# Token choice of the first mixture layer: `or` with a pointer operand, bias rows computed earlier on GpSimd and written by ScalarE, filling matmuls placed between the layer's products

## The chip, the core and the metric

The kernel runs on one core of a Trainium2 chip. Its engines are TensorE (PE in the profile, with its weight loads as PEld), VectorE (DVE), ScalarE (ACT), GpSimd (POOL) and the DMA queue of SyncE (SP). They run side by side and wait for one another through semaphores. The metric is the time of one execution on the device in microseconds, as the median of several runs.

## The reference, cut to what matters

Four pairs of a cross attention (a0 to a3) and a mixture layer (f0 to f3) run one after another on x, which is 4 batches of 512 tokens of 128 numbers. The change lies in f0 and in the preparation of a1, which is done while f0 runs. In f0 each expert chooses its 256 best tokens of each batch:

```python
gate_scores = softmax(x @ w_gate_w + w_gate_b, axis=-1)
_, top_idx = top_k(gate_scores, 2)
masked = gate_scores * one_hot(top_idx, 8).sum(axis=-2)
route = masked / (masked.sum(axis=0, keepdims=True) + 1e-6) * 4
_, seq_ids = top_k(transpose(route, (2, 0, 1)), 256)   # 8 experts x 4 batches
h = gelu(x[seq_ids] @ W1 + b1); o = h @ W2 + b2        # added back to the chosen tokens
...
# a1, 16 heads of 8 numbers, 77 keys, with biases bq, bk, bv, bo
logits = (x @ Wq.T + bq) @ (ctx @ Wk.T + bk).T / sqrt(8) + mask * -1e9
```

## The kernel before, in words

The program is written out by hand: every engine has one list of instructions in a fixed order, and a semaphore stands between any two engines.

**Token choice (`dve_f0`).** The 32 rows (4 batches by 8 experts) of 512 route values are laid out as RT on 32 partitions. The 256th largest value of each row is found bit by bit from the highest bit down in 31 steps (the loop from L1761), all on VectorE and each step dependent on the one before. A step has four instructions: L1763 sets the next bit with an `or` of `th` and a column of `bits` (32x1, a TENSOR_TENSOR), L1765 counts the values not below it (32x512 with an accumulator), L1767 and L1769 keep or drop the bit (32x1, TENSOR_SCALAR with a pointer operand). Behind the loop L1772 to L1778 settle ties and write the 0/1 rows `selb`. L1778 releases TensorE by `r0["sel"]`.

**The products (`pe_f0`).** The hidden layer of all tokens stands ready in `work`. TensorE spreads `selb` over the hidden rows (`spread`, L1662), VectorE multiplies (L1786), ScalarE rounds to bf16 (L1700), VectorE takes the rest (L1790), and TensorE multiplies with W2 (`down`, L1673 to L1677: four passes of 128 tokens for each batch, a pass being eight matmuls of 128 columns of which the last two, L1676 and L1677, have 32 rows of weights). VectorE adds the result to x (L1795) and the norm of the next attention begins: `pe_norm` (L299) in front of the last `down`, then ScalarE (L317, L319) and GpSimd (L286).

**Filling matmuls (`pe_keep_clock`).** L308 multiplies a tile of ones with itself into bank 4, which nobody reads: 4 behind each head in `pe_prep`, and 100 in front of the wait for `selb`.

**Preparation of a1.** ScalarE (`act_prep`) and GpSimd (`pool_prep1`) split the products of the keys into bf16 parts (L578, L583, L664), then the values (L590, L672 to L679). The bias row `bqf` (32 x 308) comes last: ScalarE copies it from PSUM (L593), GpSimd computes on it (L685 to L690) and writes it out for each head into rows 96 to 127 of the selection tiles `selq` (L693, four instructions of 32x1232). The last of these raises `m1["chain"]` to 7. GpSimd's next norm and TensorE's a1 wait for that.

After f0 TensorE begins a1 with twelve steps of products (L733, L735, L737), each followed by a maximum on VectorE (L747).

Of the kernel before, what the change touches and what calls it, by code (L numbers as in the profile page):

```python
# [5 lines left out]
ALU = mybir.AluOpType  # L6
# [6 lines left out]
B = 4  # L13
S = 512
QT = S // 128
# [54 lines left out]
def build(nc, A, out):  # L70
    with ExitStack() as ctx:
# [87 lines left out]
        seld = V[:, 1860:2476].bitcast(BF16)  # L159
        mpart = [V[0:128 if i == 0 else KC, 2476 + 256 * i:2732 + 256 * i].bitcast(BF16) for i in range(3)]  # L160
        negm = V[0:KC, 3244:3756]
        selq = [attn[:, b, 128:744].bitcast(BF16) for b in range(B)]

        crow = sb("crow", [KC, B, D])
        cxf = sb("cxf", [128, KA])
# [136 lines left out]

        turned = [0]

        def pe_keep_clock(pe, n):

            for _ in range(n):
                nc.tensor.matmul(bank(4), ones[:, 0:128], ones[:], start=True, stop=True)  # L308

        def act_norm(act, m):  # L310
            act.wait_ge(N["tp"], m["n"] + 1)
# [243 lines left out]
        def act_prep(act, l):  # L555
            if l == 1:
                act.wait_ge(m1["up"], 1)
                act.wait_ge(m1["pr"], 1)
                nc.scalar.activation(uws, bank(7, 32), ACT.Copy, scale=SC[1])
                nc.scalar.activation(uwq[:, 96:112], bank(7, 16, off=16), ACT.Copy, scale=SC[1])  # L560
                nc.scalar.activation(uwq[:, 112:128], bank(7, 16, off=16), ACT.Copy, scale=SC[1]).then_inc(m1["us"], 1)
            for g in range(NH[l] // 4):
                act.wait_ge(R["gp"], GB[l] + g + 1)
                o = bank(g % 2)
                hi = nc.scalar.activation(Gh[:, 4 * g:4 * g + 4, :], o.rearrange("p (h d) -> p h d", h=4), ACT.Copy, scale=SC[l])
                if l == 1:
                    if g >= 2:
                        act.wait_ge(R["gl"], GB[l] + g - 1)
                    hi = nc.scalar.activation(full[g % 2], o, ACT.Copy, scale=SC[l])
                hi.then_inc(R["gh"], 1)  # L570
            if l == 1:
                act.wait_ge(m1["us"], 1)
            for h in range(NH[l]):
                act.wait_ge(R["mp"], HB[l] + h + 1)
                o = bank(2 + h % 2, KA)
                ob = o.rearrange("p (b k) -> p b k", b=B)
                if l == 1:
                    nc.scalar.activation(Mh[:, :, h, :], ob, ACT.Identity, bias=uws[:, h:h + 1])  # L578
                    if h < 2:
                        act.wait_ge(R["gl"], GB[l] + 4)  # L580
                    else:
                        act.wait_ge(R["ml"], HB[l] + h - 1)
                    nc.scalar.activation(full[h % 2][:, 0:KA], o, ACT.Identity, bias=uws[:, h:h + 1]).then_inc(R["mh"], 1)  # L583
                else:
                    nc.scalar.activation(Mh[:, :, h, :], ob, ACT.Copy).then_inc(R["mh"], 1)
            if l == 1:
                act.wait_ge(R["ml"], HB[l] + 16)
                for i in range(2):
                    act.wait_ge(R["vp"], VB_[l] + 2 * i + 2)
                    nc.scalar.activation(full[i][:, 0:16 * NSEG], bank(5 + i, 16 * NSEG), ACT.Copy).then_inc(R["vc"], 1)  # L590
                act.wait_ge(m1["bq"], 1)
                act.wait_ge(m1["pr"], 3)
                nc.scalar.activation(bqf, ps[96:128, 7 * BANK:7 * BANK + KA], ACT.Copy).then_inc(m1["bqf"], 1)  # L593
            if l == 0:
                act.wait_ge(R["vm"], l + 1)
                for n, (b, c, w, dst) in enumerate(v_steps(l)):
                    act.wait_ge(R["vp"], VB_[l] + n + 1)
                    src = bank(5 + n % 2, w, KC).rearrange("p (h d) -> p h d", d=DIM[l])
                    nc.scalar.activation(dst[0], src, ACT.Copy).then_inc(R["vh"], 1)
# [30 lines left out]
        def pool_prep1(pool):  # L630
# [31 lines left out]
            for h in range(16):  # L662
                pool.wait_ge(R["mh"], HB[l] + h + 1)
                nc.gpsimd.tensor_tensor(Ml[:, :, h, :], full[h % 2][:, 0:KA].rearrange("p (b k) -> p b k", b=B), Mh[:, :, h, :],  # L664
                                        ALU.subtract).then_inc(R["ml"], 1)

            n = 2
            for i in range(2):
                vf = full[i][:, 0:16 * NSEG].rearrange("p (b s d) -> p b s d", b=2, d=8)
# [7 lines left out]
                nc.gpsimd.tensor_copy(vh, vf).then_inc(m1["mm"], 1)  # L677
                pool.wait_ge(m1["mm"], 3 * i + 3)
                nc.gpsimd.tensor_tensor(vl_, vf, vh, ALU.subtract).then_inc(R["ve"], 2)  # L679

            pool.wait_ge(R["ve"], VB_[1] + B)
            pool.wait_ge(m1["bqf"], 1)
            pool.wait_ge(m1["sd"], 16 * B)
            qa, qb = [delta[96:128, 16 + i:17 + i].to_broadcast([32, KA]) for i in range(2)]
            nc.gpsimd.tensor_copy(bq1, bqf).then_inc(m1["bqf"], 1)  # L685
            pool.wait_ge(m1["bqf"], 2)
            nc.gpsimd.tensor_tensor(bq1, bq1, qb, ALU.mult)
            nc.gpsimd.tensor_tensor(bqf, bqf, qa, ALU.mult).then_inc(m1["bqf"], 1)
            pool.wait_ge(m1["bqf"], 3)
            nc.gpsimd.tensor_tensor(bqf, bqf, bq1, ALU.add).then_inc(m1["bqf"], 1)  # L690
            pool.wait_ge(m1["bqf"], 4)
            for b in range(B):
                last = nc.gpsimd.tensor_tensor(selq[b][96:128, :].rearrange("p (h k) -> p h k", h=16),  # L693
                                               bqf[:, b * KC:(b + 1) * KC].unsqueeze(1).to_broadcast([32, 16, KC]),
                                               delta[96:128, 0:16].unsqueeze(2).to_broadcast([32, 16, KC]), ALU.mult)
            last.then_inc(m1["chain"], 1)


        GROUPS = [(0, 6), (6, 6), (12, 4)]
# [931 lines left out]
        def pe_f0(pe):  # L1631
            s = F[0]
            pe.wait_ge(fsp["lo"], B * STAGES_PER_BATCH + 1)
            pe_norm0(pe, norm_of(1, B - 1))
            pe_router0(pe, B - 1)
            for b in range(B):
                for g in range(2):
                    if b:
                        pe.wait_ge(s["g"], 2 * b + g - 1)
                    o = bank(g)  # L1640
                    wh, wl = fw(0, 8 + 128 * g, 128), fw(0, 8 + 128 * g, 128, fl)
                    nc.tensor.matmul(o, wh, xh[:, b, :], start=True, stop=False)
                    nc.tensor.matmul(o, wh, xl[:, b, :], start=False, stop=False)
                    nc.tensor.matmul(o, wl, xh[:, b, :], start=False, stop=True).then_inc(s["h"], 1)

            for q in range(QT):
                pe.wait_ge(r0["rte"], q + 1)
                last = nc.tensor.transpose(bank(4, 128, 32, off=128 * q), msr[:, q, :], identf[:])
            last.then_inc(r0["rt"], 1)
            pe.wait_ge(s["g"], 8)  # L1650
            pe_prep(pe, 1)
            pe_keep_clock(pe, 100)
            pe.wait_ge(r0["sel"], 1)
            pe.wait_ge(m1["bqf"], 1)
            pe.wait_ge(R["mh"], HB[1] + 16)
            pe.wait_ge(R["vc"], 2)

            def spread(b):
                for g in range(2):
                    if b >= 2:  # L1660
                        pe.wait_ge(r0d["hs"], 2 * (b - 2) + g + 1)
                    nc.tensor.matmul(bank(2 * (b % 2) + g), expd[:, b, g, :], selb, start=True, stop=True).then_inc(r0d["sb"], 1)  # L1662

            def down(b):
                pe.wait_ge(r0d["kl"], b + 1)
                if b >= 2:
                    pe.wait_ge(done, s["first"] + b - 1)
                for q in range(QT):
                    o = bank(4 + b % 2, 128, off=128 * q)
                    for g in range(2):  # L1670
                        kh, kl_ = [part[b][:, g, 128 * q:128 * q + 128] for part in (kept_h, kept_l)]
                        wh, wl = [fw("x", 256 + 128 * g, 128, part) for part in (fh, fl)]
                        nc.tensor.matmul(o, kh, wh, start=g == 0, stop=False)  # L1673
                        nc.tensor.matmul(o, kh, wl, start=False, stop=False)
                        nc.tensor.matmul(o, kl_, wh, start=False, stop=False)
                    nc.tensor.matmul(o, selb[:, 128 * q:128 * q + 128], b2s[:, 0, b, :], start=False, stop=False)  # L1676
                    last = nc.tensor.matmul(o, selb[:, 128 * q:128 * q + 128], b2s[:, 1, b, :], start=False, stop=True)  # L1677
                last.then_inc(r0d["o"], 1)

            spread(0)  # L1680
            spread(1)
            for b in range(B):
                if b + 2 < B:
                    spread(b + 2)
                down(b)
                if b == 2:
                    pe_norm(pe, norm_of(2, 0))
# [37 lines left out]
        def dve_f0(dve):  # L1725
# [34 lines left out]
            dve.wait_ge(in_c, 16 * 11)  # L1760
            for i in range(BITS):  # L1761
                n = 4 * i
                nc.vector.tensor_tensor(thi[:, 1:2], thi[:, 0:1], bits[:, i:i + 1], ALU.bitwise_or).then_inc(r0["lp"], 1)  # L1763
                dve.wait_ge(r0["lp"], n + 1)
                nc.vector.tensor_scalar(junk, RT, th[:, 1:2], None, ALU.is_ge, ALU.add, accum_out=th[:, 2:3]).then_inc(r0["lp"], 1)  # L1765
                dve.wait_ge(r0["lp"], n + 2)
# [914 lines left out]
```

## Time and profile before

| | |
|---|---|
| median of 3 runs | 1372.34 us (1368.47, 1372.34, 1372.52) |
| the profiled execution | 1371.43 us, of which the span is 1369.6 us |
| PE / PEld busy | 1133.0 / 711.4 us (83% / 52%) |
| DVE busy | 871.9 us (64%) |
| ACT busy | 717.6 us (52%) |
| POOL busy | 641.0 us (47%) |
| mean granted TensorE clock | 0.912 |

No engine is busy throughout. Which engine sets the pace changes from stage to stage, so the whole-span shares say little of one stage; the stretch from 432 to 523 us, in which the changed lines run, has to be read by itself. The granted clock is given as a share of 2.4 GHz: 1.00 is 2.4 GHz and 0.50 is 1.2 GHz.

### The profile page before, as it was taken

What the parts mean: (1) busy time and instruction counts of PE and PEld (TensorE: products, weight loads), DVE (VectorE), ACT (ScalarE), POOL (GpSimd) and SP (SyncE); (2) the same over time, 40 slices, a digit from 0 to 9 for tenths busy, and PEclk for the clock granted to TensorE, in tenths of its full rate; (3) what the DMA queues carried; (4) which work ended last, traced back from release to release, by engine and by line L of the source; (5) the groups of instructions that cost most, each with busy time, mean ns of one, the idle gap of its engine ahead of it and who ended that gap; (6) DMA issues with size and microseconds to landing.
All of it is one profiled execution on the core that took longest, in us unless ns stands there. A gap on an engine that the chain in (4) does not pass through costs nothing.

```text
span 1369.6 us, 25794 instructions
## 1 busy us (share of the span) xinstructions
PE 1133.0 (83%) x9924; PEld 711.4 (52%) x9924; DVE 871.9 (64%) x2253; ACT 717.6 (52%) x1442; POOL 641.0 (47%) x644
## 2 busy tenths in 40 slices
PE   4578989989997998987999867768888878888766
PEld 2235555655654544544666634435554446656666
DVE  3667666777447964554678744458778854564497
ACT  2256656667774313344445344546776745555355
POOL 2145665656774723444222234524454644454266
PEclk9599999999997969999899978979999979999888
DMA  5000000000003000000000000010000000000000
GB/s 177 1 1 28 15 14 15 15 20 22 28 2 76 2 0 1 1 1 1 14 1 1 1 1 1 1 31 1 1 1 1 1 1 1 1 1 2 1 9 25
DMA packets 9350, 17.76 MB, mean 13 GB/s; under 512 B 5005, under 2 KB 5731, under 8 KB 8893
## 3 DMA queue, kind: packets, MB, share of 16 engines
q1 hardware_dynamic: 9228, 16.12, 4.1%
q8 instruction: 79, 1.29, 0.4%
q14 instruction: 43, 0.34, 0.1%
HBM read 14.52 MB, written 1.05 MB: 11 GB/s over the span
## 4 chain that ended last, share of the span: by engine, by line
PE 56%; DVE 26%; POOL 8%; ACT 4%; issue 4%; SPq 1%; DMA 0%; POOLq 0%; DVEq 0%; ACTq 0%
POOL P L1025 4%; DVE xn L266 3%; PE ps L989 3%; DVE mx L747 3%; PE ps L1845 3%; PE ps L2002 3%; PE ps L1991 2%; PE ps L1992 2%; DVE mx L1183 2%; PE ps L1993 2%; DVE work L1765 2%; PE ps L1174 2%; PE ps L1245 2%; POOL rstd L282 2%; PE ps L1248 2%
## 5 line engine op out<-in xcount | busy, mean ns | idle before, releaser
L1025 POOL TENSOR_TENSOR P<-P 128x512 bf16<-128x512 f32 (+1 forms) x304 | 352.8, 1176 | 313.7 <-ACT P L1010 312.6
L1007 ACT ACTIVATE P<-ps 128x512 bf16<-128x512 f32 (+1 forms) x272 | 162.0, 596 | 99.4 <-PE ps L1248 31.3
L1010 ACT ACTIVATE P<-ps 128x512 f32<-128x512 f32 (+1 forms) x272 | 161.7, 594 | 31.3 <-POOL P L1025 31.3
L1183 DVE TENSOR_REDUCE mx<-ps 128x1 f32<-128x589 f32 x128 | 96.9, 767 | 78.4 <-PE ps L1177 76.8
L747 DVE TENSOR_REDUCE mx<-ps 128x6 f32<-128x462 f32 x144 | 80.0, 580 | 76.4 <-PE ps L733 41.1
L266 DVE TENSOR_SCALAR xn<-x,mv,rstd 128x128 f32<-128x128 f32 x128 | 69.9, 607 | 24.9 <-POOL rstd L282 24.7
L2201 POOL TENSOR_SCALAR work<-work 128x512 f32<-128x512 f32 x36 | 35.0, 972 | 96.1 <-DVE work L2159 96.1
L2239 PE MATMUL ps<-fh,xh 128*128 128x128 bf16 x256 | 50.2, 235 | 15.8 <-DVE x L2368 12.8
L1174 PE MATMUL ps<-work,xh 128*128 128x512 bf16 x128 | 51.9, 409 | 11.5 <-DVE mx L1183 10.6
L2082 ACT ACTIVATE work<-ps,cols 128x512 f32<-128x512 f32 x72 | 47.4, 688 | 21.1 <-PE ps L1993 20.6
L844 PE MATMUL ps<-V,P 128*128 128x27 bf16 (+2 forms) x320 | 32.6, 175 | 30.4 <-POOL P L1025 30.2
L1991 PE MATMUL ps<-xh,fh 128*128 128x512 bf16 x144 | 56.9, 395 | 0.0
L1992 PE MATMUL ps<-xl,fh 128*128 128x512 bf16 x144 | 56.7, 394 | 0.0
L1993 PE MATMUL ps<-xh,fl 128*128 128x512 bf16 x144 | 56.3, 391 | 0.0
L1900 ACT ACTIVATE work<-ps 128x512 f32<-128x512 f32 x48 | 28.3, 597 | 52.2 <-PE ps L1838 52.2
L1845 PE MATMUL ps<-pw,work 128*128 128x128 f32 x384 | 51.0, 277 | 5.1 <-DVE work L1941 5.1
L280 POOL TENSOR_TENSOR veps<-mv,epst 128x4 f32<-128x4 f32 x40 | 8.0, 201 | 98.5 <-DVE mv L256 98.5
L733 PE MATMUL ps<-Mh,xh 128*128 128x462 bf16 x144 | 47.5, 363 | 7.2 <-DVE mx L747 6.4
L1845 PEld LDWEIGHTS ps<-pw,work 128*128 128x128 f32 x384 | 48.1, 191 | 9.8 <-DVE work L1941 6.1
L286 POOL TENSOR_TENSOR xl<-xt,xh 128x512 bf16<-128x512 f32 x32 | 37.4, 1167 | 33.7 <-ACT xh L319 33.6
L1265 PE MATMUL ps<-V,P 128*128 128x65 bf16 (+1 forms) x384 | 45.0, 194 | 7.7 <-POOL P L1025 7.6
L1245 PE MATMUL ps<-xh,work 128*128 128x512 bf16 x128 | 49.2, 384 | 2.6 <-ACT P L1010 1.8
(438 smaller groups left out, 3828.5 us busy)
## 6 DMA issues: line engine op xcount, KB each, us to landing
work<-in_fw SPq DMA_DIRECT2D x12, 439.0 KB, 3.4
pw<-in_pw SPq DMA_DIRECT2D x1, 3008.0 KB, 11.3
attn<-in_selB SPq DMA_DIRECT2D x4, 308.0 KB, 3.7
x<-in_x SPq DMA_DIRECT2D x1, 1024.0 KB, 5.5
attn<-in_g SPq DMA_DIRECT2D x1, 1024.0 KB
out_x<-x SPq DMA_DIRECT2D x4, 256.0 KB, 2.1
attn<-in_g SPq DMA_DIRECT2D x1, 512.0 KB
V<-in_selA SPq DMA_DIRECT2D x1, 308.0 KB, 3.0
```

The source lines that it names most:

```text
L266: last = nc.vector.tensor_scalar(xn[:, j, :], src[:, j, :], mv[:, j, 0:1], rstd[:, j:j + 1], ALU.subtract, ALU.mult)
L747: nc.vector.tensor_reduce(mx[:, q, h0:h0 + n], bank(j % 2, n * KC).rearrange("p (h k) -> p h k", h=n), AX, ALU.max).then_inc(s["mx"], 1)
L1007: nc.scalar.activation(Ph[n % 3][0:rows, :], src, ACT.Exp, **kw)
L1010: nc.scalar.activation(Pf[n % 2][0:rows, :], src, ACT.Exp, **kw).then_inc(s["ex"], 1)
L1025: nc.gpsimd.tensor_tensor(Pl[n % 3][0:rows, :], Pf[n % 2][0:rows, :], Ph[n % 3][0:rows, :], ALU.subtract).then_inc(s["pl"], 1)
L1174: nc.tensor.matmul(bank(pair), xq, MX[:, h % 2, :], start=True, stop=True)
L1183: nc.vector.tensor_reduce(mx[:, q, h:h + 1], ps[:, p:p + 512 + KC], AX, ALU.max).then_inc(L[0]["mx"], 1)
L1245: nc.tensor.matmul(o, mh, xh[:, b, :], start=True, stop=False)
L1845: last = nc.tensor.matmul(bank(5 + u % 2, 128, off=128 * q), hb[8 + u % 2][:, 128 * q:128 * q + 128], wdown(u), start=True, stop=True)
L1991: nc.tensor.matmul(o, wh, xh[:, b, :], start=True, stop=False)
L1992: nc.tensor.matmul(o, wh, xl[:, b, :], start=False, stop=False)
L1993: nc.tensor.matmul(o, wl, xh[:, b, :], start=False, stop=True).then_inc(s["h"], 1)
```

## The change

Four edits:

- L1763 becomes a TENSOR_SCALAR: the column of `bits` is its pointer operand and no longer its second tensor.
- GpSimd computes the bias row (before L685 to L690) directly behind the heads and in front of the values (before L672 to L679).
- The selection rows are written by ScalarE in 16 activations of 32x308, one for each head, with the head's column of `delta` as scale; the four GpSimd instructions of L693 are gone.
- 78 instead of 100 filling matmuls stand in front of the wait for `selb`, and 32 new ones (into bank 6) stand among the products: 3 behind the first four spreads, 7 in front of the first `down`, 2 in front of each other `down`, and 1 behind each of the 16 passes.

```diff
+        selqs = attn[:, :, 128:744].bitcast(BF16)
+        selq = [selqs[:, b, :] for b in range(B)]
...
-        def pe_keep_clock(pe, n):
+        def pe_keep_clock(pe, n, spare=4):
 
             for _ in range(n):
-                nc.tensor.matmul(bank(4), ones[:, 0:128], ones[:], start=True, stop=True)
+                nc.tensor.matmul(bank(spare), ones[:, 0:128], ones[:], start=True, stop=True)
...
                 nc.scalar.activation(bqf, ps[96:128, 7 * BANK:7 * BANK + KA], ACT.Copy).then_inc(m1["bqf"], 1)
+                act.wait_ge(m1["bqf"], 4)
+                for h in range(16):
+                    last = nc.scalar.activation(selqs[96:128, :, h * KC:(h + 1) * KC], bqf.rearrange("p (b k) -> p b k", b=B),
+                                                ACT.Copy, scale=delta[96:128, h:h + 1])
+                last.then_inc(m1["chain"], 1)
...
-            for b in range(B):
-                last = nc.gpsimd.tensor_tensor(selq[b][96:128, :].rearrange("p (h k) -> p h k", h=16),
-                                               bqf[:, b * KC:(b + 1) * KC].unsqueeze(1).to_broadcast([32, 16, KC]),
-                                               delta[96:128, 0:16].unsqueeze(2).to_broadcast([32, 16, KC]), ALU.mult)
-            last.then_inc(m1["chain"], 1)
...
-            pe_keep_clock(pe, 100)
+            pe_keep_clock(pe, 78)
             pe.wait_ge(r0["sel"], 1)
...
-                last.then_inc(r0d["o"], 1)
+                    if q == QT - 1:
+                        last.then_inc(r0d["o"], 1)
+                    pe_keep_clock(pe, 1, 6)
 
             spread(0)
             spread(1)
+            pe_keep_clock(pe, 3, 6)
             for b in range(B):
                 if b + 2 < B:
                     spread(b + 2)
+                pe_keep_clock(pe, 2 if b else 7, 6)
                 down(b)
...
-                nc.vector.tensor_tensor(thi[:, 1:2], thi[:, 0:1], bits[:, i:i + 1], ALU.bitwise_or).then_inc(r0["lp"], 1)
+                nc.vector.tensor_scalar(thi[:, 1:2], thi[:, 0:1], bits[:, i:i + 1], None, ALU.bitwise_or).then_inc(r0["lp"], 1)
```

TensorE's order at the end of the preparation, before; `ps<-ones` are the filling matmuls, `expd` the spreads, `fh`, `fl` and `b2s` the parts of the products:

```order
L431 MATMUL ps<-ctxT,P 128x308
L432 MATMUL ps<-cxf,P 128x308
L308 MATMUL ps<-ones 128x512 x100
L1662 MATMUL ps<-P,expd 128x512 x6
L1673 MATMUL ps<-fh,work 128x128
L1674 MATMUL ps<-fl,work 128x128
L1675 MATMUL ps<-fh,work 128x128
L1673 MATMUL ps<-fh,work 128x128
L1674 MATMUL ps<-fl,work 128x128
L1675 MATMUL ps<-fh,work 128x128
L1676 MATMUL ps<-b2s,P 128x128
L1677 MATMUL ps<-b2s,P 128x128
```

The same place in the changed kernel, whose lines are numbered anew:

```order
L309 MATMUL ps<-ones 128x512 x78
L1661 MATMUL ps<-P,expd 128x512 x4
L309 MATMUL ps<-ones 128x512 x3
L1661 MATMUL ps<-P,expd 128x512 x2
L309 MATMUL ps<-ones 128x512 x7
L1672 MATMUL ps<-fh,work 128x128
L1673 MATMUL ps<-fl,work 128x128
L1674 MATMUL ps<-fh,work 128x128
L1672 MATMUL ps<-fh,work 128x128
L1673 MATMUL ps<-fl,work 128x128
L1674 MATMUL ps<-fh,work 128x128
L1675 MATMUL ps<-b2s,P 128x128
L1676 MATMUL ps<-b2s,P 128x128
L309 MATMUL ps<-ones 128x512
```

The fillers in front shrink by 22, and 10 stand in the first gaps, with one more at the end of each pass.

GpSimd's order behind the last head, before, with the values (`bvx`, `rmask`, V) first and the bias row (`cxl`, `cxf`, then `attn`) last:

```order
L664 TENSOR_TENSOR Ml<-P,Mh 128x4x77
L672 TENSOR_TENSOR aT<-aT,bvx 128x400
L674 TENSOR_TENSOR aT<-aT,rmask 128x400
L677 CAST V<-aT 128x50x8
L679 TENSOR_TENSOR V<-aT,V 128x50x8
L672 TENSOR_TENSOR P<-P,bvx 128x400
L674 TENSOR_TENSOR P<-P,rmask 128x400
L677 CAST V<-P 128x50x8
L679 TENSOR_TENSOR V<-P,V 128x50x8
L685 CAST cxl<-cxf 32x308
L687 TENSOR_TENSOR cxl<-cxl,delta 32x308
```

The same place in the changed kernel:

```order
L670 TENSOR_TENSOR Ml<-P,Mh 128x4x77
L676 CAST cxl<-cxf 32x308
L678 TENSOR_TENSOR cxl<-cxl,delta 32x308
L679 TENSOR_TENSOR cxf<-cxf,delta 32x308
L681 TENSOR_TENSOR cxf<-cxf,cxl 32x308
L688 TENSOR_TENSOR aT<-aT,bvx 128x400
L690 TENSOR_TENSOR aT<-aT,rmask 128x400
L693 CAST V<-aT 128x50x8
L695 TENSOR_TENSOR V<-aT,V 128x50x8
```

The bias row has moved in front of the values, and the four writes to `attn` have left GpSimd; ScalarE has them as `L597 ACTIVATE attn<-cxf,delta 32x4x77 x16` between L594 (before L593) and its four L1703 (before L1700).

## Rows read from the trace of the kernel before

**Rows 1.** The chain of waits from 432 to 523 us, by line.
```profile
by line: DVE work L1765 25.6%; DVE th L1763 12.3%; DVE th L1767 7.2%; DVE th L1769 7.2%; PE ps L1673 5.7%; PE ps L737 4.7%; issue 3.9%; PE ps L1676 3.8%; PE ps L1675 3.7%; PE ps L1674 3.7%; PE ps L733 3.1%; DVE work L1786 2.7%; DVE mx L747 
```
**Rows 2.** Groups, 432.3 to 484 us: line, operation, shapes, count | busy, mean ns.
```profile
L1765 DVE TENSOR_SCALAR_CACHE_REDUCE work<-work,th 32x512 f32<-32x512 f32 x31 | 22.7, 733 | 1.1
L1763 DVE TENSOR_TENSOR th<-th,bits 32x1 int32<-32x1 int32 x31 | 10.9, 350 | 1.1
L1769 DVE TENSOR_SCALAR th<-th 32x1 f32<-32x1 f32 x31 | 6.2, 201 | 1.1
```
**Rows 3.** Single lines, all of them: ns shortest/median/longest, first and last start.
```profile
L1763 DVE TENSOR_TENSOR th<-th,bits x31: 147/149/1902, 432.4 to 480.9; 32x1 int32<-32x1 int32 x31
...
L1769 DVE TENSOR_SCALAR th<-th x31: 201/201/203, 433.6 to 482.9; 32x1 f32<-32x1 f32 x31
...
L266 DVE TENSOR_SCALAR xn<-x,mv,rstd x128: 330/342/1436, 34.7 to 1299.2; 128x128 f32<-128x128 f32 x128
```
**Rows 4.** Timeline of DVE: start, us, instruction [idle before].
```profile
475.48 1.90 DVE L1763 TENSOR_TENSOR th<-th,bits 32x1 int32<-32x1 int32 x1
...
478.66 0.93 DVE L1763 TENSOR_TENSOR th<-th,bits 32x1 int32<-32x1 int32 x1
...
487.28 0.41 DVE L1778 CAST P<-aT 32x512 bf16<-32x512 f32 x1
```
**Rows 5.** Timeline of POOL.
```profile
465.00 1.03 POOL L672 TENSOR_TENSOR aT<-aT,bvx 128x400 f32<-128x400 f32 x1 [2.69 <-ACT P L590]
...
472.31 0.44 POOL L685 CAST cxl<-cxf 32x308 bf16<-32x308 f32 x1
...
475.11 8.92 POOL L693 TENSOR_TENSOR attn<-cxf,delta 32x1232 bf16<-32x1232 f32 x4
```
**Rows 6.** Single lines on ACT that touch cxf, as in rows 3.
```profile
L2472 ACT ACTIVATE cxh<-cxf x1: 459/459/459, 15.7 to 15.7; 128x308 bf16<-128x308 f32 x1
...
L593 ACT ACTIVATE cxf<-ps x1: 420/420/420, 465.8 to 465.8; 32x308 f32<-32x308 f32 x1
```
**Rows 7.** Timeline of PE; rows that start together are merged.
```profile
481.63 5.78 PE L308 MATMUL ps<-ones 128*128 128x512 bf16 x26
...
487.75 1.03 PE L1662 MATMUL ps<-P,expd 32*128 32x512 bf16 x4 [0.35 <-DVE P L1778]
...
491.94 0.29 PE L1673 MATMUL ps<-fh,work 128*128 128x128 bf16 x1 [1.96 <-DVE work L1790]
...
492.44 0.31 PE L1675 MATMUL ps<-fh,work 128*128 128x128 bf16 x1
492.69 0.28 PE L1676 MATMUL ps<-b2s,P 32*128 32x128 bf16 x1
...
493.01 0.29 PE L1673 MATMUL ps<-fh,work 128*128 128x128 bf16 x1
...
510.89 0.56 PE L733 MATMUL ps<-Mh,xh 128*128 128x462 bf16 x1
```
**Rows 8.** Windows: stretch, length, busy (count) of PE, PEld, DVE, ACT, POOL; clock.
```profile
484.00:490.50 6.50, 5.21 (x22) 1.84 (x20) 5.78 (x10) 0.94 (x1) 0.03 (x1) 1.00 0.00 0
490.50:492.00 1.50, 0.07 (x1) 0.07 (x2) 1.40 (x3) 1.18 (x2) 0.00 (x0) 0.56 0.00 0
492.00:511.00 19.00, 19.00 (x135) 12.00 (x136) 10.18 (x24) 3.34 (x4) 2.39 (x3) 0.50 0.00 1
511.00:514.50 3.50, 3.50 (x11) 1.40 (x11) 1.64 (x3) 0.00 (x0) 0.00 (x0) 0.50 0.00 0
```
**Rows 9.** Timeline of PE in the last layer, at clock 1.00.
```profile
1296.08 0.22 PE L2239 MATMUL ps<-fh,xh 128*128 128x128 bf16 x1
...
1296.25 0.22 PE L2239 MATMUL ps<-fh,xh 128*128 128x128 bf16 x1
```
**Rows 10.** Timeline of DVE, maxima of a1 at clock 1.00.
```profile
519.16 1.12 DVE L747 TENSOR_REDUCE mx<-ps 128x6 f32<-128x462 f32 x2 [0.15 <-PE ps L737]
...
521.65 1.12 DVE L747 TENSOR_REDUCE mx<-ps 128x6 f32<-128x462 f32 x2 [0.16 <-PE ps L737]
```

More of the change, by code:

```diff
@@ L161, in build @@
         negm = V[0:KC, 3244:3756]
-        selq = [attn[:, b, 128:744].bitcast(BF16) for b in range(B)]
+        selqs = attn[:, :, 128:744].bitcast(BF16)
+        selq = [selqs[:, b, :] for b in range(B)]
         crow = sb("crow", [KC, B, D])
@@ L665, in pool_prep1 @@
                                         ALU.subtract).then_inc(R["ml"], 1)
+            pool.wait_ge(m1["bqf"], 1)
+            pool.wait_ge(m1["sd"], 16 * B)
+            qa, qb = [delta[96:128, 16 + i:17 + i].to_broadcast([32, KA]) for i in range(2)]
+            nc.gpsimd.tensor_copy(bq1, bqf).then_inc(m1["bqf"], 1)
+            pool.wait_ge(m1["bqf"], 2)
+            nc.gpsimd.tensor_tensor(bq1, bq1, qb, ALU.mult)
+            nc.gpsimd.tensor_tensor(bqf, bqf, qa, ALU.mult).then_inc(m1["bqf"], 1)
+            pool.wait_ge(m1["bqf"], 3)
+            nc.gpsimd.tensor_tensor(bqf, bqf, bq1, ALU.add).then_inc(m1["bqf"], 1)
+            pool.wait_ge(m1["bqf"], 4)
             n = 2
@@ L679, in pool_prep1 @@
                 nc.gpsimd.tensor_tensor(vl_, vf, vh, ALU.subtract).then_inc(R["ve"], 2)
[L681 to L691, printed above, removed]
-            for b in range(B):
-                last = nc.gpsimd.tensor_tensor(selq[b][96:128, :].rearrange("p (h k) -> p h k", h=16),
-                                               bqf[:, b * KC:(b + 1) * KC].unsqueeze(1).to_broadcast([32, 16, KC]),
-                                               delta[96:128, 0:16].unsqueeze(2).to_broadcast([32, 16, KC]), ALU.mult)
-            last.then_inc(m1["chain"], 1)
         GROUPS = [(0, 6), (6, 6), (12, 4)]
```

## The prediction

> **What bounds the kernel now.** I read the chain of waits first, for the stretch in which the changed lines run. From 432 to 523 us it is VectorE's bit loop for half of its length: L1765, L1763, L1767 and L1769 have 25.6, 12.3, 7.2 and 7.2% [rows 1]. Behind the loop TensorE's passes and VectorE's maxima take turns. So the loop is the path up to the selection rows `selb`, and neither TensorE, ScalarE nor GpSimd can move the end before it.
>
> Then I read the groups of the loop. The `or` L1763 is as small as L1769, one number on 32 partitions, but takes 350 ns in the mean against 201 [rows 2]. Its shortest and median are 147 and 149 ns and its longest 1902, while L1769 never leaves 201 to 203 [rows 3]. The timeline says when it is long: 1.90 us at 475.48 and 0.93 at 478.66, and a third like the second at 480.87; all three lie inside the 8.92 us in which GpSimd writes the selection rows (L693) [rows 4, 5]. The `or` is the instruction of the loop with two tensors as inputs, and it waits for GpSimd; the two with a pointer operand beside it do not.
>
> Last I read TensorE behind the loop. `selb` is written at 487.28 + 0.41 = 487.69 and TensorE starts 0.06 later; the fillers had ended at 481.63 + 5.78 = 487.41, so they just cover the wait [rows 4, 7]. Then it has four spreads and little else until the first pass at 491.94, where it waited 1.96 us for VectorE [rows 7]. The granted clock is 1.00 up to 490.5, with TensorE busy 5.21 of 6.50 us. From 490.5 to 492 it is busy for 0.07 us and the clock falls to 0.50, which is 1.2 GHz. It stays there for all 19 us of passes, busy throughout, and for 3.5 us of the maxima of a1 behind them [rows 8]. That is the second thing to be won here.
>
> **The change part by part.**
>
> *The `or` with a pointer.* 31 instructions of 350 ns become 31 of the kind of L1769, which also has a pointer operand, one column and one operation: 10.9 us become 31 x 0.201 = 6.2 us, a gain of 4.7 [rows 2]. The gaps around it stay. Bounds: if the new form also waited for GpSimd, only the three long waits inside L693 would go, since that work leaves GpSimd: 1.75 + 0.78 + 0.78 = 3.3 us, less 31 x (0.201 - 0.149) = 1.6 for the slower form, so 1.7 us are left. If the new form took 149 ns, the gain would be 10.9 - 4.6 = 6.3. I take 4.7, because L1769 is the nearest row in every respect but the number type.
>
> What speaks for the lower bound is L266, a TENSOR_SCALAR with two pointers on 128x128: it has a median of 342 ns but a longest of 1436 [rows 3]. So this instruction can be held up too when its tile is large. The Trainium skill ("SBUF — State Buffer", section "Who interferes with whom") says that VectorE and GpSimd share one pair of ports under an exclusive lock; that an instruction with two inputs from SBUF contends with a GpSimd instruction that reads it; and that `tensor_scalar`, outside its accumulating form, can enter a two-port mode and then contends as well. The trace agrees for L1763 and for L266. Applied to the new `or`, the rule alone would leave the loop the 1.7 us of the lower bound; L1767 and L1769 beside it, 62 instructions of 32x1 that are never stretched, say 4.7.
>
> *The bias row earlier.* GpSimd was idle for 2.69 us ahead of 465.00 and needs the copy that ScalarE ends at 465.8 + 0.42 = 466.2 [rows 5, 6]. It then computes for 475.11 - 472.31 = 2.8 us, until 469.0, and the values, 472.31 - 465.00 = 7.3 us, follow until 476.3 [rows 5]. It was busy until 475.11 + 8.92 = 484.0. Nobody on the path waits for it. Value: 0, covered by the loop, which now ends at about 478.4. If GpSimd were 2 us later its values would lie beside the tie instructions L1774 to L1777; that would cost some tenths.
>
> *The selection rows on ScalarE.* 16 activations of 308 columns out of SBUF; the nearest row is L2472, 0.459 us on 128 partitions, and the one out of PSUM has 0.420 [rows 6]. 16 x 0.46 = 7.3 us, from 469.0 to 476.4; at double that, 483.7. Behind them in ScalarE's queue stands only L1700, which cannot begin before `selb` has been spread, and `m1["chain"]` is wanted later still, by the norm of a1. Value: 0. The same 8.92 us of GpSimd are gone, but this is already counted in the loop.
>
> *Fewer fillers in front.* One filler takes 5.78 / 26 = 0.22 us [rows 7], start to start 0.217. 22 fewer end 4.8 us earlier, at 482.6, against `selb` at 487.69 - 4.7 = 483.0. With 100 of them the loop's gain would have been worth the 0.3 us of cover and no more. Value: 0, as long as the 4.7 hold.
>
> *Fillers among the products.* A pass at 1.2 GHz takes 493.01 - 491.94 = 1.07 us [rows 7]. In the last layer, at 2.4 GHz, three such matmuls start within 0.17 us, 0.056 each, against 0.10 here [rows 7, 9]. If all of the pass shrinks with the clock it takes 0.54; if only the eight matmuls do, and the change to weights of 32 rows (0.25 from 492.44 to 492.69) does not, about 0.68. With its filler of 0.217 it takes 0.75 to 0.90; I take 0.88, since the changes of weights look like fixed time. 16 passes: 16 x 0.19 = 3.0 us less. The two spreads of the last batch, 0.26 each at full clock [rows 7], save 0.4. The six fillers in front of the later products cost 6 x 0.217 = 1.3. The ten in the first gaps cost nothing: the first pass waits for VectorE until 4.25 us behind `selb` with or without them, and 10 x 0.217 = 2.2 us fit into the gap from the spreads to there. VectorE is not in the way: from 492 to 511 us it is busy for 10.18 of 19 [rows 8]. Gain 2.1 us, bounds 1.8 and 4.2, if the clock stays at 1.00. If it does not, a pass takes 1.07 + 0.43 and each filler 0.43: 16 x 0.43 + 6 x 0.43 = 9.5 us are lost instead.
>
> I take it that the clock stays. It fell where TensorE had nothing to do, and that gap is filled; short matmuls with a load of weights each run at 1.00 in the last layer [rows 8, 9].
>
> *The maxima of a1.* From 510.89 to 521.65 + 1.12 = 522.77 they take 11.9 us, of which 3.5 and more at 0.50 [rows 7, 8, 10]. At 1.00 three steps take 521.65 - 519.16 = 2.49, so twelve take 10.0, and the first one's lead 0.2: 10.2. Gain 1.7, bounds 1 and 1.9.
>
> Sum: 4.7 + 2.1 + 1.7 = 8.5 us. Against the profiled execution's 1371.43 that is 1362.9. The median of the runs stands 0.9 above the profiled one, which would make it 1363.8; I say 1363.5.
>
> **The rivals.**
>
> *The loop's gain alone.* The clock comes back late or falls once among the passes, or the later stages give back what the products won: 1371.4 - 4.7 = 1366.7. For it: the clock stayed at 0.50 for 19 us of these same passes, so they do not raise it themselves, and one slip lasts. Against it: holding is not raising, and the fillers are of the kind that ran at 1.00 before 487.41.
>
> *Fillers shorter than the wait (slower).* The new `or` waits for GpSimd as L266 does. Then the loop wins only 1.7 us, `selb` comes at 486.0, and the 78 fillers end at 482.6. TensorE stands idle for 3.4 us, about as long as where the clock fell before [rows 7, 8], and goes through the products at 0.50 with 32 fillers of 0.43 among them: 1371.4 - 1.7 + 9.5 = 1379.2. Since the longer matmuls may raise the clock again midway, 1375 to 1379. [...]
>
> *The clock falls all the same (slower).* The loop gains, but the clock falls in the first gaps: 1371.4 - 4.7 + 9.5 = 1376.2. Against it: only some 0.5 us without work are left in front of the first pass.
>
> *Luck downstream.* Everything behind 523 us comes 8.5 us earlier, and the clock falls and rises anew in many later stages; each place costs more or less as it falls. The runs of before are 4.1 us apart with one and the same program. That is 2 to 4 us to either side, towards 1359 or 1367.
>
> **How the numbers follow.** Forecast 0.66, the loop alone 0.16, downstream luck to the good side 0.09, fillers shorter than the wait 0.05, clock falling 0.04. A difference of 0.3%, 4.1 us, is what can be told from none. The forecast is faster with 9 in 10 of its chance, the loop alone (4.7 us) with about 6 in 10, luck fully; together 0.60 + 0.10 + 0.09, with a little of the mixed cases: 0.80. Slower: 0.07. Same: 0.13. The range reaches from 1358.5, the upper bounds of loop and products together with a little luck, to 1368.5, the loop alone with bad luck.
>
> **What would show it.** L1763 at 201 ns without a long one, and `selb` near 483.0. ScalarE's 16 activations done by 477 and GpSimd by 476.5. The clock at 1.00 from 483 to beyond the first maxima, passes of 0.88 us with the filler, and the first L733 some 21.3 us behind `selb` where it is 23.2 now. The prediction is wrong if L1763 stays near 350 ns, if the clock reads 0.50 in the passes, or if the gain up to the last maximum is there and the end is not earlier.

## The result and the profile after

The changed kernel takes 1362.12 us in the median of 5 runs (1360.79 to 1366.86), the kernel before 1371.85 us beside it (5 runs). The ratio over all these runs is 0.9944 with a 95% interval of 0.9927 to 0.9961: 0.56% or 7.7 us faster (the two medians alone are 9.7 us apart). A second series on another occasion gave 0.9937 (0.9924 to 0.9951). The profiled execution took 1361.57 us, with a span of 1359.8 us; the forecast was 1362.9 for it and 1363.5 for the median.

The chain of waits over the same stretch, from the start of the bit loop to the last maximum (that of before is [rows 1]):

```profile
by line: DVE work L1768 28.6%; DVE th L1772 8.1%; DVE th L1766 8.1%; DVE th L1770 8.1%; PE ps L309 8.0%; issue 4.3%; PE ps L736 4.0%; DVE mx L746 3.8%; PE ps L1675 3.1%; DVE work L1789 3.0%; PE ps L732 2.6%; PE ps L1672 2.4%; PE ps L1674 2.
```

The new `or` (L1766) weighs the same as the two instructions beside it, where it had 1.7 times their share. The fillers (L309) are now on the chain with 8%, which is what the last experiment goes after. Its group, from 432 to 484 us (busy us, mean ns), and its shortest, median and longest:

```profile
L1766 DVE TENSOR_SCALAR th<-th,bits 32x1 int32<-32x1 int32 x31 | 6.2, 201 | 1.1
...
L1766 DVE TENSOR_SCALAR th<-th,bits x31: 200/201/203, 432.8 to 477.4; 32x1 int32<-32x1 int32 x31
```

Against [rows 2, 3] the 10.9 us have become 6.2 and no instruction is longer than 203 ns. GpSimd's and ScalarE's timelines for the moved work (start, us), against [rows 5, 6]:

```profile
466.64 0.44 POOL L676 CAST cxl<-cxf 32x308 bf16<-32x308 f32 x1 [3.93 <-ACT cxf L594]
...
475.76 0.92 POOL L695 TENSOR_TENSOR V<-P,V 128x400 bf16<-128x400 f32 x1
...
469.39 7.13 ACT L597 ACTIVATE attn<-cxf,delta 32x308 bf16<-32x308 f32 x16 [2.82 <-POOL cxf L681]
```

Both are done by 476.7, before the loop ends at 478.9. Then TensorE's timeline around the products; the counterparts are in [rows 7]:

```profile
477.72 5.34 PE L309 MATMUL ps<-ones 128*128 128x512 bf16 x24
483.57 1.03 PE L1661 MATMUL ps<-P,expd 32*128 32x512 bf16 x4 [0.51 <-DVE P L1781]
484.54 0.82 PE L309 MATMUL ps<-ones 128*128 128x512 bf16 x3
485.29 0.60 PE L1661 MATMUL ps<-P,expd 32*128 32x512 bf16 x2
485.82 1.68 PE L309 MATMUL ps<-ones 128*128 128x512 bf16 x7
487.76 0.23 PE L1672 MATMUL ps<-fh,work 128*128 128x128 bf16 x1 [0.25 <-DVE work L1793]
...
488.64 0.22 PE L1672 MATMUL ps<-fh,work 128*128 128x128 bf16 x1
...
504.05 0.36 PE L732 MATMUL ps<-Mh,xh 128*128 128x462 bf16 x1
```

The first gap is filled but for 0.25 us, a pass with its filler takes 488.64 - 487.76 = 0.88 us, and the first product of the maxima starts at 504.05. The windows (length, busy time and count of PE, PEld, DVE, ACT, POOL, then the granted clock) show 1.00 where [rows 8] had 0.50:

```profile
490.00:495.00 5.00, 5.00 (x46) 2.70 (x46) 4.02 (x14) 0.84 (x2) 1.23 (x2) 1.00 0.00 0
495.00:500.00 5.00, 5.00 (x51) 3.17 (x50) 3.71 (x8) 0.40 (x1) 0.00 (x0) 1.00 0.02 5
500.00:505.00 5.00, 5.00 (x46) 2.99 (x45) 0.97 (x2) 1.23 (x2) 1.16 (x1) 1.00 0.00 0
```

For every run I split the stretch into three parts: from the first `or` to the end of `selb`, from there to the first product of the maxima, and the twelve maxima. All numbers are us read from the timelines; "sum" is against the 90.4 us of before, and the last column is the measured ratio to the kernel before, with its interval.

| kernel | to `selb` | products | maxima | sum | ratio |
|---|---|---|---|---|---|
| before | 55.3 | 23.2 | 11.9 | 0 | 1 |
| changed | 50.7 | 20.5 | 10.4 | -8.8 | 0.9944 (0.9927 to 0.9961) |
| or_back | 52.8 | 20.5 | 10.4 | -6.7 | 0.9959 (0.9944 to 0.9975) |
| or_only | 54.6 | 23.7 | 12.2 | +0.1 | 0.9994 (0.9976 to 1.0013) |
| or_78 | 54.5 | 23.2 | 12.2 | -0.5 | 1.0002 (0.9989 to 1.0015) |
| no_fill | 50.7 | 23.2 | 12.3 | -4.2 | 0.9975 (0.9961 to 0.9988) |
| gap_fill | 50.7 | 20.9 | 11.9 | -6.9 | 0.9961 (0.9949 to 0.9972) |
| pool_sel | 55.7 | 24.4 | 10.4 | +0.1 | 1.0000 (0.9991 to 1.0010) |
| fill_only | 55.3 | 20.5 | 10.4 | -4.2 | 0.9976 (0.9967 to 0.9985) |
| front_60 | 50.7 | 23.3 | 10.4 | -6.0 | 0.9958 (0.9945 to 0.9970) |
| waits_filled | 50.6 | 17.1 | 10.4 | -12.3 | 0.9892 (0.9877 to 0.9906) |

A thousandth is 1.4 us, so every ratio agrees with its sum within its interval except the last, which is 2.5 us better than its sum. Of the 9.8 us between the two spans 8.8 lie in this stretch. The changed kernel reaches the first `or` 0.4 us later and needs 1.4 us less behind the maxima; there the programs are the same (see the last section).

### The profile page after: what moved, and what is told of

It reads as the page before. It is cut to its first block, busy times and chain, and to the rows that moved or that the text cites. A ratio compares the mean times of both kernels' runs of the same rounds, so it can differ in the third digit from the quotient of the medians.

```text
span 1359.8 us, 25827 instructions
## 1 busy us (share of the span) xinstructions
PE 1126.1 (83%) x9934; PEld 707.4 (52%) x9934; DVE 867.4 (64%) x2253; ACT 724.1 (53%) x1458; POOL 631.4 (46%) x640
## 4 chain that ended last, share of the span: by engine, by line
PE 56%; DVE 26%; POOL 8%; ACT 4%; issue 4%; SPq 1%; DMA 0%; POOLq 0%; DVEq 0%; ACTq 0%
POOL P L1024 4%; DVE xn L267 3%; PE ps L988 3%; DVE mx L746 3%; PE ps L1848 3%; PE ps L2005 3%; PE ps L1994 2%; PE ps L1995 2%; DVE mx L1182 2%; PE ps L1996 2%; DVE work L1768 2%; PE ps L1173 2%; PE ps L1244 2%; POOL rstd L283 2%; PE ps L1247 2%
## 5 line engine op out<-in xcount | busy, mean ns | idle before, releaser
L267 DVE TENSOR_SCALAR xn<-x,mv,rstd 128x128 f32<-128x128 f32 x128 | 69.9, 607 | 23.7 <-POOL rstd L283 23.6
L2085 ACT ACTIVATE work<-ps,cols 128x512 f32<-128x512 f32 x72 | 47.4, 688 | 21.1 <-PE ps L1996 20.6
```

The costliest lines, as they stand in the source:

```text
L267: last = nc.vector.tensor_scalar(xn[:, j, :], src[:, j, :], mv[:, j, 0:1], rstd[:, j:j + 1], ALU.subtract, ALU.mult)
```

## The experiments

**The `or` back (or_back).** The changed kernel with

```diff
-nc.vector.tensor_scalar(thi[:, 1:2], thi[:, 0:1], bits[:, i:i + 1], None, ALU.bitwise_or)
+nc.vector.tensor_tensor(thi[:, 1:2], thi[:, 0:1], bits[:, i:i + 1], ALU.bitwise_or)
```

> The changed kernel with the `or` of the bit loop (L1766) as a TENSOR_TENSOR again; nothing else. Theory (the `or` with two tensors waits for GpSimd's work): the three long waits inside the selection rows stay away, since ScalarE writes these; what is left is the waiting beside the heads, values and bias row, 6.3 - 3.3 = 3.0 us in the trace of before. The group's busy time is 31 x 0.149 + 3.0 = 7.6 us against 6.2, `selb` comes 1.4 us later, the 78 fillers end 1.9 us ahead of it, and the clock still holds through the products: about 1363.5 us, 1.4 above the changed kernel. Rival 1 (the wait of the `or` was due to something else than GpSimd, such as the integer type): busy time 10.9 us as before, 4.7 us later. Rival 2 (fillers shorter than the wait): the 1.9 us without work lets the clock fall to 0.50 in the products, 1.4 + 4 to 9 us slower.

Measured 1364.0 us, ratio 0.9959. The group of the `or` from 430 to 482 us:

```profile
L1766 DVE TENSOR_TENSOR th<-th,bits 32x1 int32<-32x1 int32 x31 | 8.4, 270 | 1.1
```

It takes 8.4 us, not 7.6 and not 10.9. With 31 x 0.149 = 4.6 us for an `or` that does not wait, the waiting was 6.3 us before and is 3.8 us here. So 2.5 us of it went with the selection rows and the new order, less than the 3.3 us expected. The instructions that are still long lie beside GpSimd's other work: one of 0.70 us at 458.04 ends together with GpSimd's L670 (457.97 + 0.75), and six between 467 and 476.5 lie beside the bias row and the values. The type is not the cause, since the pointer form has the same int32 and stays at 201 ns. `selb` comes 2.1 us later than with the pointer. TensorE stood idle for 1.02 us ahead of the spreads and the clock stayed at 1.00:

```profile
483.86 1.03 PE L1661 MATMUL ps<-P,expd 32*128 32x512 bf16 x4 [1.02 <-DVE P L1781]
```

The ratio alone does not tell this kernel from the changed one; the timeline does.

**The pointer `or` alone (or_only).** The kernel before with that one line in the other direction.

> The kernel before with the pointer `or` alone: 100 fillers, bias row and selection rows on GpSimd at their old place. Theory (the fillers just cover the wait): the `or` group falls to 6.2 us, but TensorE works through its 100 fillers until about 487.4 us, so the first spread starts at 487.4 to 487.5 instead of 487.75; gain 0.3 us, same time as before within the measurement. Rival (the loop alone bounds): the whole 4.7 us are gained, 1367 us.

Measured 1368.42 us, ratio 0.9994: no gain. The mark of the expected reason is there, with TensorE still in its 100 fillers when `selb` is ready at 488.76:

```profile
487.69 1.67 PE L308 MATMUL ps<-ones 128*128 128x512 bf16 x7
```

But it costs only 0.5 us here, because `selb` itself is 54.6 us behind the start of the loop, not 50.7. That I had not expected. The next run has the cause.

**The pointer `or` and 78 fillers (or_78).** As or_only, with

```diff
-            pe_keep_clock(pe, 100)
+            pe_keep_clock(pe, 78)
```

> The kernel before with the pointer `or` and 78 instead of 100 fillers in front of the wait; bias row and selection rows still on GpSimd at their old place, no fillers among the products. Theory (moving the selection rows to ScalarE was worth nothing once the `or` no longer waits for GpSimd, as the prediction had it): first spread 4.6 us earlier, clock falls as before, gain 4.6 us, about 1367 us. Rival (the selection rows, on GpSimd until 484.0 us, now lie beside the tie instructions from 478.4 us on, of which one is a 32x512 TENSOR_SCALAR and two have two tensors from SBUF; each can wait up to 2.2 us): 2 to 4 us of the gain are lost, the tie instructions are stretched, TensorE is idle for that long, and the gain is 1 to 3 us.

Measured 1370.52 us, ratio 1.0002. The rival is right in its mechanism: the gain up to `selb` is 0.8 us, just below its 1 to 3. VectorE's timeline behind the loop, and GpSimd's selection rows:

```profile
480.02 0.47 DVE L1774 TENSOR_SCALAR work<-work,th 32x512 f32<-32x512 f32 x1
480.53 3.16 DVE L1775 TENSOR_TENSOR_SCAN work<-ones,work 32x512 f32<-32x512 bf16 x1
483.72 2.57 DVE L1776 SCALAR_TENSOR_TENSOR work<-work,th 32x512 f32<-32x512 f32 x1
486.33 0.68 DVE L1777 TENSOR_TENSOR aT<-aT,work 32x512 f32<-32x512 f32 x1
...
475.67 10.08 POOL L693 TENSOR_TENSOR attn<-cxf,delta 32x1232 bf16<-32x1232 f32 x4
```

The loop ends 4.6 us earlier, and so the tie instructions now lie beside L693. The scan takes 3.16 us (1.21 in the changed kernel) and the next 2.57 (0.74): 3.8 us are given back. TensorE stands idle for 4.28 us, and the mean clock from 487.5 to 492 is 0.54:

```profile
487.51 2.45 PE L1662 MATMUL ps<-P,expd 32*128 32x512 bf16 x6 [4.28 <-DVE P L1778]
```

GpSimd's four writes themselves last 10.08 us against 8.92 [rows 5], so both sides wait. The Trainium skill ("SBUF — State Buffer", section "Who interferes with whom") describes such an exclusive lock for VectorE instructions with two inputs in SBUF; the trace agrees for these two.

**The selection rows on GpSimd (pool_sel).** The changed kernel with the 16 activations taken out and the four GpSimd instructions back, behind the values.

> The changed kernel with the selection rows written by GpSimd again, behind the values, and not by ScalarE. Theory (ties wait for GpSimd, as the kernel before with the pointer `or` and 78 fillers showed, whose `selb` came 54.5 us behind the start of the loop instead of 50.7): GpSimd writes the rows from about 476.7 to 485.7 us, the tie instructions from 478.9 on are stretched, `selb` comes 3 to 5 us later, TensorE stands idle for about 4 us in front of the spreads; with the clock still up the loss is 4 us, with the clock down up to 9. Rival (the prediction's reading: nothing waits for GpSimd there once the `or` has one tensor): same time as the changed kernel.

Measured 1371.41 us, ratio 1.0000: the whole gain is gone. VectorE's timeline, and TensorE's first spreads:

```profile
481.40 1.65 DVE L1778 TENSOR_SCALAR work<-work,th 32x512 f32<-32x512 f32 x1
483.08 3.15 DVE L1779 TENSOR_TENSOR_SCAN work<-ones,work 32x512 f32<-32x512 bf16 x1
486.27 2.57 DVE L1780 SCALAR_TENSOR_TENSOR work<-work,th 32x512 f32<-32x512 f32 x1
...
490.06 1.88 PE L1662 MATMUL ps<-P,expd 32*128 32x512 bf16 x4 [5.46 <-DVE P L1782]
```

Here the TENSOR_SCALAR of 512 columns waits as well (0.47 us in the kernel before), while those of one column stay at 200 to 203 ns in this run too. `selb` is 5.0 us later. TensorE stood idle for 5.46 us, the clock fell, and the products took 24.4 us, 3.9 more than in the changed kernel. Only the 1.5 us of the maxima are left, since the clock was back at 1.00 in the second pass. The bias row stands at its new, early place in this run. So the loss belongs to the selection rows; what the early bias row is worth by itself no run shows.

**No fillers among the products (no_fill).** The three calls with bank 6 are taken out, the 78 stay.

> The changed kernel without the 32 fillers among the products; the 78 in front stay. Theory (the clock falls in the gap between the spreads and the first pass): clock 0.50 in the passes, a pass 1.07 us, first maximum product 23.2 us behind `selb` instead of 20.5, maxima 11.9 instead of 10.4: 4 us slower than the changed kernel, about 1366 us. Rival (the fillers are not needed, the clock holds through the gap): passes at 1.00 take 0.65 us, and the time is 3 us below the changed kernel, 1359 us.

Measured 1368.15 us, ratio 0.9975, as the theory has it; the maxima take 12.3 us where 11.9 were expected. Windows:

```profile
487.00:489.00 2.00, 0.38 (x1) 0.09 (x1) 2.00 (x3) 1.84 (x2) 0.00 (x0) 1.00 0.00 0
489.00:508.00 19.00, 18.61 (x132) 11.85 (x132) 10.53 (x24) 3.61 (x5) 2.39 (x3) 0.50 0.00 1
```

TensorE has 0.38 us of work in 2 and the clock is at 0.50 for the next 19 us.

**The fillers alone (fill_only).** The kernel before with the 32 fillers among the products.

> The kernel before with the 32 new fillers among the products and nothing else: the `or` with two tensors, 100 fillers in front, bias row and selection rows on GpSimd at their old place. Theory (the fillers' part of the gain does not depend on the others): `selb` 55.3 us behind the start of the loop as before, first product of the maxima 20.5 us behind `selb` instead of 23.2, the twelve maxima in 10.4 us instead of 11.9: 4.2 us faster than before, about 1367 us. Rival (the fillers cost what they give): 0 to 1 us.

Measured 1367.99 us, ratio 0.9976. Every number of the theory came out: 55.3, 20.5 and 10.4 us. The clock over the passes:

```profile
492.00:508.00 16.00, 16.00 (x155) 9.73 (x155) 10.20 (x23) 3.34 (x4) 2.39 (x3) 1.00 0.00 1
```

The parts of the gain add up to within 0.4 us: 4.2 for the fillers and 4.2 for all the rest (no_fill) against 8.8 together.

**60 fillers in front (front_60).** 78 becomes 60.

> The changed kernel with 60 instead of 78 fillers in front of the wait for `selb`. They end 18 x 0.217 = 3.9 us earlier, so TensorE stands idle for about 4.4 us in front of the first spread. Theory (the clock falls where TensorE stands idle for three microseconds and more, and the short passes with their fillers raise it late if at all): clock 0.50 in the first part of the products, every pass there 1.5 us instead of 0.87, and the time 3 to 9 us above the changed kernel. Rival (an idle stretch in front of the spreads costs nothing, since the fillers behind them raise the clock again at once): within 1 us of the changed kernel.

Measured 1364.99 us, ratio 0.9958, and 2.8 us more in the stretch than the changed kernel. TensorE's timeline, and two windows:

```profile
483.52 1.27 PE L1661 MATMUL ps<-P,expd 32*128 32x512 bf16 x4 [4.40 <-DVE P L1781]
484.73 1.46 PE L309 MATMUL ps<-ones 128*128 128x512 bf16 x3
...
490.04 0.31 PE L1672 MATMUL ps<-fh,work 128*128 128x128 bf16 x1
...
491.33 0.22 PE L1672 MATMUL ps<-fh,work 128*128 128x128 bf16 x1
...
487.00:490.00 3.00, 3.00 (x8) 1.03 (x8) 2.90 (x4) 1.52 (x2) 0.00 (x0) 0.50 0.00 0
490.00:495.00 5.00, 5.00 (x41) 2.75 (x40) 1.32 (x5) 0.13 (x1) 0.00 (x0) 0.90 0.00 0
```

After 4.40 us without work the clock fell, the ten fillers took twice their time, and the first product started 2.3 us late. Then the clock was back before the second pass. So one pass and not several ran at 0.50, and the loss is just below the 3 to 9 us that I had expected. The three microseconds of my theory are not shown: TensorE stood idle at this place for 1.02 us in or_back and kept the clock, and for 4.28 in or_78 and lost it, and no run lies between.

**Fillers in the first gaps only (gap_fill).** The 16 behind the passes and the six in front of the later products are taken out.

```diff
-                pe_keep_clock(pe, 2 if b else 7, 6)
+                if b == 0:
+                    pe_keep_clock(pe, 7, 6)
...
-                    pe_keep_clock(pe, 1, 6)
```

> The changed kernel with only the ten fillers of the first gaps (3 behind the first spreads, 7 in front of the first product); the 16 behind the passes and the six in front of the later products are gone. Theory (only the gap has to be filled, short matmuls hold a clock that is up): clock 1.00 through the passes, a pass 0.65 us, first product of the maxima 22 x 0.217 = 4.8 us earlier at most, less where TensorE then waits for VectorE's parts (its list from the first residual on takes 5 us until the parts of batch 2 are ready), so 2 to 3 us faster than the changed kernel, about 1359.5 us. Rival (the fillers behind the passes hold the clock, as passes alone stood at 0.50 for 19 us before): the clock falls within the passes and the time is 2 to 3 us above the changed kernel.

Measured 1365.13 us, ratio 0.9961. Neither theory holds as a whole. TensorE's timeline, and a window behind the wait:

```profile
486.86 0.23 PE L1672 MATMUL ps<-fh,work 128*128 128x128 bf16 x1 [0.25 <-DVE work L1793]
...
487.51 0.23 PE L1672 MATMUL ps<-fh,work 128*128 128x128 bf16 x1
...
492.31 0.22 PE L1675 MATMUL ps<-b2s,P 32*128 32x128 bf16 x1
...
493.96 0.29 PE L1672 MATMUL ps<-fh,work 128*128 128x128 bf16 x1 [1.37 <-DVE work L1793]
...
495.00:500.00 5.00, 5.00 (x36) 3.53 (x36) 2.35 (x5) 0.60 (x1) 0.00 (x0) 0.50 0.02 3
```

For two batches the bare passes (without fillers) run at 0.65 us each, at full clock. Then TensorE is ahead of VectorE, waits 1.37 us for the parts of batch 2 and goes on at half clock. So what lost the clock is again the wait, or so it looks; whether the bare passes in front had a share in it was open.

**Fillers where TensorE waits (waits_filled).** gap_fill with six more fillers in front of the product of batch 2, and the changed kernel again on the same chip.

```diff
-                if b == 0:
-                    pe_keep_clock(pe, 7, 6)
+                pe_keep_clock(pe, (7, 0, 6, 0)[b], 6)
```

> Fillers only where TensorE waits: 3 behind the first spreads, 7 in front of the first product, 6 in front of the product of batch 2, where TensorE waited 1.37 us for VectorE in the kernel with the first ten alone and the clock fell behind that; none behind the passes and none in front of batches 1 and 3. Theory (the passes hold a clock that is up, only the waits lose it): clock 1.00 throughout, passes of 0.65 us, first product of the maxima about 17.1 us behind `selb` instead of 20.5, maxima 10.4 us; 3.4 us below the changed kernel, about 1358.7 us. Rival (passes without fillers cannot hold the clock over the second half of the products): clock 0.50 from batch 2 on, first product 19 to 21 us behind `selb`, maxima 11.9; 0 to 2 us above the changed kernel.

> The changed kernel once more, word for word, on the same chip as the next one. Expected: about 1362 us, 0.56% below the kernel before.

Measured 1353.84 us (4 runs), ratio 0.9892, with the changed kernel at 1359.64 (0.9937) beside it. It beats both kernels. TensorE's timeline, and a window:

```profile
492.76 1.47 PE L309 MATMUL ps<-ones 128*128 128x512 bf16 x6
494.19 0.23 PE L1672 MATMUL ps<-fh,work 128*128 128x128 bf16 x1
...
499.91 0.37 PE L732 MATMUL ps<-Mh,xh 128*128 128x462 bf16 x1
...
495.00:500.00 5.00, 5.00 (x61) 3.53 (x60) 2.59 (x5) 1.23 (x2) 1.15 (x1) 1.00 0.02 3
```

The clock holds through 16 bare passes once the wait is filled, and the maxima begin 17.06 us behind `selb`, where 17.1 was expected. This is 3.5 us less than in the changed kernel, and as much as the 16 fillers that it has less: 16 x 0.217 = 3.5. The two medians are 5.8 us apart and the two profiled executions only 2.7, of which 3.5 lie in the stretch and -0.8 in front of it; so the traces do not show where the rest of the 5.8 comes from.

## Why the prediction was right, point by point

In the stretch 8.5 us were forecast and 8.8 measured: 4.6 up to `selb`, 2.7 in the products and 1.5 in the maxima. The mechanisms of the `or` and of the clock were right. One step was wrong, the value of the selection rows, and it did not show in the sum.

- *The `or`.* Forecast 4.7 us, measured 10.9 - 6.2 = 4.7, and no long one: L1769 was the right neighbour, and the integer type changed nothing.
- *Bias row and selection rows.* The times were close: GpSimd ends at 476.7 (forecast 476.3), ScalarE at 476.5 (476.4, though one takes 0.53 us and not 0.46; they start 0.44 apart). The value of the step was wrong. I gave it 0 beside the loop's gain, and priced a GpSimd that is late at some tenths. or_78 and pool_sel show 3.8 and 5.0 us: without this move the faster `or` only carries the tie instructions into L693. The four combinations make it plain, from the first `or` to `selb`: 55.3 with neither, 54.5 with the pointer alone, 52.8 with the move alone, 50.7 with both. ("Alone" refers to the edits that act up to `selb`; bias row and selection rows count as one move.) The sum was right because both were made, and I had booked the whole of it on the `or`. That the wrong price did no harm was luck.
- *Fewer fillers in front.* Ended at 483.06, `selb` at 483.51. The distance of 0.45 was forecast as 0.4. With 100 they would have ended 22 x 0.217 = 4.8 us later, at about 487.8, and held up the spreads by some 4.3 us (an estimate). or_only shows only 0.5 us for the 100, as the `selb` of that kernel was late for the other reason.
- *Fillers among the products.* A pass of 0.88 us was forecast and measured; the change to weights of 32 rows takes 0.15 us at full clock. Gain 23.2 - 20.5 = 2.7 us where 2.1 was forecast. Most of the difference are the transposes of the norm, which the sum had left out: they take 0.4 us now and took 0.9 before. The first product of the maxima comes 20.5 us behind `selb`; the prediction says 21.3, where its own gain of 2.1 makes it 21.1.
- *The maxima.* Forecast 1.7, measured 1.5.
- *The rivals.* The slower case, fillers shorter than the wait, has its mechanism (front_60, pool_sel), but I had priced it at 9.5 us for a clock that stays down. The products lost 2.8 us behind an idle time of 4.40 us and 3.9 behind one of 5.46, because the clock came back in the first or second pass. Behind no_fill's gap, with bare passes, it did not. Nor is the comparison right by which I let the clock fall: the idle time in front of the first pass of before was 1.96 us [rows 7], not about 3.4.
- The remaining 1 us of the difference between the spans lies in stages that are the same, and so I call it luck; that it is the clock's was not tested. The gain also moves between the two series, 9.7 and 9.1 us by the medians, 0.56 and 0.63% by the ratios.

## What to carry to other kernels

An instruction that is hidden behind another one has to be priced at the place where it will lie after the change: here the work beside a short critical instruction would have moved beside longer ones and taken back 3.8 of the 4.6 us that were won, and giving it to a third engine is what kept them. Filling matmuls belong where TensorE waits, one for each 0.22 us of the wait and no more. Between matmuls that follow each other anyway they only cost, as long as the clock is up: 3.5 us for 16 of them here. Count the fillers in front of a wait anew whenever the wait gets shorter.

## What the runs showed that I had not expected

In these runs the bare passes kept the clock with which they started. They stood at 0.50 for 19 us in no_fill and at 1.00 for all 16 in waits_filled. In front_60 the clock came back within the first pass, behind six spreads and ten fillers of 512 columns at 0.50. And the shorter idle time was not always the harmless one: 1.02 us in front of the spreads, behind fillers, left the clock up (or_back); 1.37 us behind bare passes lost it (gap_fill).

The stages before and after the stretch differ by more than many an edit is worth. The first `or` starts between 430.99 (or_back) and 434.45 us (no_fill), behind a program that is the same in both, and the part behind the maxima takes between 842.5 and 847.5 us. The windows of TensorE in these two runs, first or_back:

```profile
50.00:100.00 50.00, 34.49 (x234) 0.89 0.00 1
...
200.00:250.00 50.00, 45.45 (x494) 1.00 0.07 20
```

and no_fill:

```profile
50.00:100.00 50.00, 37.33 (x218) 0.81 0.00 1
...
200.00:250.00 50.00, 45.57 (x466) 0.93 0.07 20
```

The mean clock of the same stage is 0.81 in one run and 0.89 in the other, and 0.93 and 1.00 in the later one. A single profile therefore says little in its span about a change of 3 us, while the parts of the stretch agree to 0.1 us wherever the program is the same, but for the maxima behind passes at 0.50, which take 11.9 to 12.3.
